# Filling TensorE's thin step slots: reads of every fill's bank awaited, fills moved behind thin slots, and a fuller start of the expert work

**Profiler page.** How to read it: one execution, slowest core, us unless ns; L and a number is a source line. 1 busy time by engine, 2 the same in 40 slices (tenths; PEclk the granted TensorE clock), 3 DMA queues, 4 the chain that set the end, 5 groups by cost and what they waited for, 6 DMA issues and landing times.

```text
span 594.3 us, 25791 instructions
## 1 busy us (share of the span) xinstructions
PE 548.6 (92%) x10458; PEld 508.8 (86%) x10458; DVE 403.8 (68%) x1774; ACT 264.3 (44%) x1223; POOL 209.5 (35%) x404
## 2 busy tenths in 40 slices
PE   7899996687799999999999999999999999889996
PEld 5799885565579999999999999999999998788995
DVE  4666756657654687778767777777777776665554
ACT  4455555455533455344434444444445444333232
POOL 0344445654611234135133241351232415432332
PEclk8655555555557999999979999999999999999998
DMA  8234443232200022011201120012002111202220
GB/s 317 107 93 143 126 155 90 82 91 65 77 10 2 30 47 67 27 32 30 56 2 31 48 71 24 30 30 65 12 12 57 40 28 49 43 10 79 65 62 29
DMA packets 26791, 36.16 MB, mean 61 GB/s; under 512 B 4848, under 2 KB 19376, under 8 KB 26544
## 3 DMA queue, kind: packets, MB, share of 16 engines
q1 hardware_dynamic: 26240, 33.72, 18.8%
q10 hardware_dynamic: 432, 0.79, 0.4%
HBM read 30.63 MB, written 3.87 MB: 58 GB/s over the span
## 4 chain that ended last, share of the span: by engine, by line
PE 73%; DVE 11%; ACT 6%; issue 4%; POOL 2%; DMA 2%; SPq 1%; DVEq 0%; ACTq 0%; POOLq 0%
PE bM L626 17%; PE bR L522 15%; PE bZ L522 13%; PE bN L530 8%; PE bO L644 8%; PE bM L504 4%; DVE h L901 3%; DVE act L1065 2%; DVE act L1068 2%; PE bA L572 2%; DVE act L1073 2%; ACT act L781 1%; ACT h_mul L707 1%; PE bO L504 1%; ACT steps L710 1%
## 5 line engine op out<-in xcount | busy, mean ns | idle before, releaser
L522 PE MATMUL bR<-h,whh_hi 128*128 128x16 f16 x2048 | 149.7, 175 | 28.1 <-DVE h L901 26.1
L626 PE MATMUL bM<-xc_hi,w13s 128*128 128x256 f32 x800 | 173.3, 295 | 0.0
L522 PEld LDWEIGHTS bR<-h,whh_hi 128*128 128x128 f16 x2048 | 111.1, 99 | 53.0 <-DVE h L901 40.6
L1206 POOL TENSOR_TENSOR act_lo<-act,act_hi 128x256 fp32r<-128x256 f32 x100 | 73.6, 736 | 165.5 <-ACT act_hi L776 72.3
L626 PEld LDWEIGHTS bM<-xc_hi,w13s 128*128 128x128 f32 x800 | 126.7, 193 | 0.6
L705 ACT ACTIVATE n_mul<-bR 128x8 f32<-128x8 f32 x256 | 46.2, 180 | 173.7 <-PE bR L522 173.4
L522 PE MATMUL bZ<-h,whh_hi 128*128 128x16 f16 x2048 | 117.6, 172 | 0.0
L626 PE MATMUL bM<-xc_lo,w13s 128*128 128x256 f32 x400 | 100.2, 292 | 3.0 <-POOL xc_lo L1197 3.0
L522 PEld LDWEIGHTS bZ<-h,whh_hi 128*128 128x128 f16 x2048 | 98.6, 99 | 0.0
L901 DVE TENSOR_TENSOR_SCAN h<-h_mul,steps 128x24 f16<-128x24 f32 x256 | 58.3, 228 | 56.6 <-ACT steps L710 56.2
L881 DVE TENSOR_TENSOR_SCAN n_sum<-n_mul,bN 128x24 f32<-128x24 f32 x256 | 51.5, 201 | 59.5 <-ACT n_mul L705 55.8
(11 more groups left out here) (187 smaller groups left out, 1088.2 us busy)
## 6 DMA issues: line engine op xcount, KB each, us to landing
stage<-in_w SPq DMA_DIRECT2D x37, 256.0 KB, 2.7
wt<-c_scratch SPq DMA_DIRECT2D x80, 64.0 KB, 2.7
gi_scratch<-gis SPq DMA_DIRECT2D x7, 384.0 KB, 3.3
gi<-gi_scratch SPq DMA_DIRECT2D x7, 384.0 KB, 3.7
wt<-c_scratch SPq DMA_DIRECT2D x16, 112.0 KB, 2.8
wt<-c_scratch SPq DMA_DIRECT2D x16, 96.0 KB, 2.8
wgf<-in_wgT SPq DMA_DIRECT2D x1, 1408.0 KB, 10.4
wt<-c_scratch SPq DMA_DIRECT2D x16, 80.0 KB, 2.5
```

What stands on the lines that cost most here:

```text
L522: mm = e.matmul(wide(sums, slot, c), wt[:, k, g * D + c * P:g * D + (c + 1) * P], h16[:, part, 12 * k + 2:12 * k + 12:3].rearrange("p (w b ...
L626: mm = e.matmul(bM[c % 3][:, 256 * g:256 * g + 256], w13s[:, f, low, g, i % NC, :], xp[:, xb, i % NC, :], start=(i == 0), stop=(i == 5))
L1206: e.tensor_tensor(act_lo[:, c % 2, :], act[:, c % 3, :], act_hi[:, c % 2, :].bitcast(F32), ALU.subtract).then_inc(S["m_lo"], 1)
```

**Timings so far.**

- time, median of 3 runs: 595.54 us (592.88 to 599.85)
- the profiled execution's own time: 596.12 us
- its span in the trace: 594.3 us
- mean granted TensorE clock: 0.846
- TensorE matmul busy: 548.6 us, 92%
- VectorE busy: 403.8 us, 68%
- ScalarE busy: 264.3 us, 44%
- GpSimd busy: 209.5 us, 35%
- chain that ended last, share by engine: PE 73%, DVE 11%, ACT 6%

**Reference program.**

```python
for t in range(256):                       # GRU, 4 rows at once, h starts as cond
    gi, gh = x[:, t] @ W_ih + b_ih, h @ W_hh + b_hh
    r, z = sigmoid(gi_r + gh_r), sigmoid(gi_z + gh_z)
    h = (1 - z) * tanh(gi_n + r * gh_n) + z * h
y = bitlinear(hs, w_gate); g, u = split(y)  # rms norm, int8 activations, ternary weights
x = x + bitlinear(g * sigmoid(g) * u, w_down)
c = causal_conv4(x, cond)                   # depthwise, 4 taps
weights = top6(softmax(c @ gate_w.T))       # 16 experts, renormalised
x = x + sum_e weights[:, e] * swiglu(c, w13[e], w2[e]) + swiglu(c, sw13, sw2)
```

**Change tried.** Three things change in the plan and one in how a fill is written.

- The fills in slots 87 to 90 are gone.
- Slots before `BLOCK_AT[0] + 3` get a credit of 3,600 in place of 1,900. The loop starts at slot 91, so these are slots 91 and 92.
- While the recurrence runs, a slot from 91 on whose planned columns, the quantized layer's among them, are under 1,536 gets fills of 256 columns up to that number.
- A fill now waits until ScalarE has read this step's sums in `bR` (or `bZ`, in each eighth slot), and adds into columns 256 to 511 of that bank, which hold copies of the step sums that nothing reads, with an identity as its weights.

```diff
-PACE, FAT, FAT_EVERY, TAIL_PACE = 1900, 6144, 0, 2048
+PACE, FIRST_PACE, FAT, FAT_EVERY, TAIL_PACE, STREAM = 1900, 3600, 6144, 0, 2048, 1536
...
-    for t in range(BLOCK_AT[0] - 3, BLOCK_AT[0] + 1):
-        pe[t] = [Piece("fill", t, 5)]
     t, credit = BLOCK_AT[0] + 1, 0
     while outs:
         todo = pe.setdefault(t, [])
-        credit += (FAT if is_fat(t) else PACE if t < T else TAIL_PACE) - attn_columns(t)
+        credit += (FAT if is_fat(t) else FIRST_PACE if t < BLOCK_AT[0] + 3 else PACE if t < T else TAIL_PACE) - attn_columns(t)
...
         credit = min(credit, 512)
+        columns = attn_columns(t) + sum(256 if p.kind == "gu" else 512 for p in todo)
+        if t < T and columns < STREAM:
+            todo.append(Piece("fill", t, -(-(STREAM - columns) // 256)))
...
                 if kind == "fill":

+                    bank, read = (bZ, "z_done") if c % 8 == 0 else (bR, "r_done")
+                    e.wait_ge(S[read], c + 1)
                     for _ in range(part):
-                        e.matmul(bM[0][:, 0:256], whh_hi[:, 0, 0:P], whh_hi[:, 0, 0:256], start=True, stop=True)
+                        e.matmul(bank[:, 256:512], identb[:, :], whh_hi[:, 0, 0:256], start=False, stop=False, skip_group_check=True)
```

**Estimate beforehand.** TensorE was taken to set the pace from slot 91, the VectorE and ScalarE chain before slot 87. Terms of -1.9, +0.9 and +0.3 us summed to -0.7 us; leaning further gave 594.0 us, range 589.5 to 599.0.

**Outcome.** Change in run time: +1.0%.

The changed kernel takes 601.17 us (median of 20 runs, 597.88 to 603.78), the kernel before 594.20 us (20 runs, 591.27 to 599.85). The ratio is 1.0105, with an interval from 1.0087 to 1.0123: slower, by some 6 us. The profiled execution took 600.28 us, its span is 598.4 us.

The account below looks back on a forecast made before the run.

Parts of the forecast that it names:

- The five-matmul fills of slots 87 to 90: Slots 87 to 90: without these fills, three slots give back 0.9 us and slot 90 gives 1.02 us, together -1.9 us.
- Thirteen more expert matmuls in the first slots: Slots 91 and 92: 13 matmuls at 0.236 us cost +3.1 us; an earlier clock rise spares slot 93 some 0.7 us.
- Thirteen fewer at the end: End of the kernel, TensorE the limit: 13 fewer expert matmuls at 0.118 us each give -1.5 us.
- Fills in thin slots: Slots where TensorE has room up to the chain's length, banks already read: the added fills cost +0.3 us.
- The clock, named as the strongest way to the other side: If old fills raised the clock at 186 us, some six more slots run at half clock, 0.7 us each: 599 us.

**Why the prediction was wrong.**

It forecast 594.0 us, with 589.5 to 599.0 as the range; the time is 601.17 us.

- **The five-matmul fills of slots 87 to 90 give back 1.9 us: right.** Without them, the first state behind the last fill stands 1.7 us earlier (176.99 us in place of 178.66), from a start that was 0.2 us later. With the fills alone left out, the states were 1.9 us earlier too at slot 94; from slot 98 on, at the high clock, 1.3 us of it were left. That kernel took 593.38 us against 594.74 us.

- **Thirteen more expert matmuls in the first slots cost 3.1 us at the low clock, less 0.7 us for an earlier end of it: slightly too dear.** With the first slots at 3,600 columns alone, the state of slot 97 came 0.9 us later than before (194.09 us, 193.15), from a start at slot 87 that was 1.1 us earlier (168.21 us, 169.28): 2.0 us in place of 2.4. In the rows of the changed kernel two of these matmuls take 0.42 us (179.90 to 180.32), 0.21 us each, where the sum had 0.236. The Trainium skill ("TensorE: Matmul & The Clock Gate", section "Wait — 56ns, not 53.3ns?") puts back-to-back matmuls at the low level at their columns over 1.2 GHz, which makes 0.213 us an estimate for 256 columns, and the trace agrees. And the clock came up about 2 us earlier.

```profile
179.90 0.63 PE L627 MATMUL bM<-xc_lo,w13s 128*128 128x256 f32 x2
180.32 0.63 PE L627 MATMUL bM<-xc_hi,w13s 128*128 128x256 f32 x2
```

- **What the moved pieces do later in the recurrence was put at nothing.** Slot 109, left without its seven expert matmuls, took 1.76 us in place of 2.42. But where the second block of experts begins, from the state of slot 154 to that of slot 166, the changed kernel took 25.0 us (297.86 to 322.87), and the kernel with only the old fills left out 23.2 (297.32 to 320.51). Neither has a fall of the clock there; in the changed one TensorE waits 1.02 us for GpSimd's `xc_lo`. At slot 195 its states stood 1.2 us earlier than before (375.74 us, 376.90), but only because the trace of before had its fall of the clock behind it, worth 2.4 us (the lead of the kernel without the old fills grew from 1.3 to 3.7 us over it). By the last state the two traces, with one fall each, are level (488.15 us, 488.04). The sum had +0.5 us there (-1.9 + 3.1 - 0.7); that it is close is luck, as gains and losses that it left out cancelled.

- **Thirteen fewer at the end give 1.5 us, as TensorE is the limit there: this step failed, and with it the prediction.** It was read from a stretch, 560 to 570 us, where TensorE has no gap. But the plan is one greedy pass, so more columns in slots 91 and 92 move every later piece, and between 488 and 528 us what counts is the chain of the last tile over VectorE, ScalarE and GpSimd, with expert operations in between. Some of the moved pieces landed ahead of the tile's own. From the last state to the last router's matmuls it is 39.4 us in place of 35.8. The shorter plan shows only at the very end, behind the transposes of the router's result, with 0.7 us (55.2 in place of 55.9). And it is shorter by 2,048 columns, eight matmuls and not thirteen: from slot 110 on the plan is ahead by about that, since slot 109 was left without any expert work. At the sum's own price of 0.118 us that would be 0.9 us, not 1.5.

- **The main cause is that shifted plan of the last slots.** The changed kernel, made to follow the plan of before from slot 240 on, took 595.33 us. The kernel before, made to follow the changed one's from slot 240 on, took 600.56 us. The first slots at 3,600 columns alone took 602.04 us. Of the mechanism within it, GpSimd's order is shown, for 1.7 us of the 3.6 us between the last state and the last router: two operations of the last tile stood behind expert operations that waited 2.7 and 3.0 us for ScalarE, and putting the tile's first in those two slots alone took the changed kernel from 601.17 to 598.55 us. The rest, 1.0 us ahead of the tile's third part and 0.8 us behind its second quantization, stands where VectorE's expert operations come ahead of the tile's. Three of them moved behind the first quantization gave back 0.4 us; what the others cost stays open.

- **Fills in thin slots, +0.3 us: there were six, all in slot 109.** A plan read from the average of columns, 1,900, does not tell that. They cost nothing that shows: slot 109 took 1.76 us with them and 1.75 us in the kernel with the same pieces and no fills in that slot.

- **The clock, named as the strongest way to the other side, was the right suspect in the wrong place.** The missing fills did not delay its rise. But by each run's span and mean clock, the time at the low level, 2 x (1 - clock) x span, is 187.4 us on average in the changed kernel and 178.7 us in the 31 runs of before. In those 31 runs the span grows by 0.30 us for each us of it (least squares), so the 8.7 us more would be worth about 2.6 us: an estimate from these runs, not a test. With the 4.1 us between the two profiled spans, which have about the same time at the low level (182 and 183 us), this makes 6.7 us, beside 6.4 to 7.0 us between the medians (601.17 against 594.74 and 594.20). Why the changed plan brings more of it isn't settled. About half of it or more goes with the plan of the last slots: with these swapped, it was 181.3 us in the changed kernel and 182.8 us in the kernel before. More gaps of TensorE in the tail (it is busy 25.5 of the 32 us from 488 us on, and 28.0 before) fit it, but the kernel with GpSimd's order turned round still has 183.3 us. By the same estimate, some 1.2 us of its 2.6 us would be clock.

**What to carry to other kernels.**

In a statically planned kernel, a change of the budget in one slot changes every slot behind it: compare the two plans, and the order on each in-order engine, to the very end before pricing anything. Give the work of the critical chain the first place in its slot on every engine, so that a shift of the filler work can't stand ahead of it with a wait. And price work moved out of the tail from the stage whose wait ends last there, not from a stretch in which the busiest engine happens to be full.

**What the runs showed of the hardware.**

The clock fell to its low level for 3 to 10 us at a time, at 300 and 420 us in the middle of dense work: in the 15 us ahead of the changed kernel's fall at 420 us TensorE counts as busy throughout. The eight profiles, each of another variant, hold 17 such falls between 190 us and the last 10 us, in different places; 12 of them began within 5 us behind a router's eight matmuls of 16 columns each. Windows of the changed kernel, and then of the kernel before, over the same stretch:

```profile
420.00:425.00 5.00, 5.00 (x73) 4.81 (x70) 2.66 (x12) 1.61 (x10) 1.71 (x3) 0.50 0.00 0
425.00:430.00 5.00, 5.00 (x103) 4.92 (x101) 3.02 (x15) 1.82 (x11) 0.74 (x2) 0.82 0.01 3
```

```profile
420.00:425.00 5.00, 5.00 (x118) 4.87 (x117) 3.16 (x14) 1.92 (x11) 1.93 (x4) 1.00 0.09 25
425.00:430.00 5.00, 5.00 (x110) 4.87 (x107) 3.15 (x20) 2.09 (x11) 1.80 (x5) 1.00 0.01 3
```

TensorE counts as busy for all 5.00 us in each, yet it gets through 73 matmuls in place of 118. The states were 1.3 us earlier than before ahead of this stretch (417.99 us, 419.25) and 1.1 us later behind it (428.32, 427.23), so one such fall cost 2.4 us (2.35), as much as the one at 299 us in the kernel before. That runs of one and the same kernel lie up to 8.5 us apart here (591.45 to 599.96 us over 31 runs of the kernel before) fits it.
